# The last full tile of a gather moved to the head of the next pass, and score chunks interleaved with transposes

**Profile.** How to read it: one execution, slowest core, us unless ns; L and a number is a source line. 1 busy time by engine, 2 the same in 40 slices (tenths; PEclk the granted TensorE clock), 3 DMA queues, 4 the chain that set the end, 5 groups by cost and what they waited for, 6 DMA issues and landing times. The chain is left out here.

```text
span 14324.7 us, 127441 instructions
## 1 busy us (share of the span) xinstructions
PE 9013.3 (63%) x33792; PEld 5752.2 (40%) x33792; DVE 8973.5 (63%) x27112; ACT 5477.8 (38%) x12847; POOL 8160.7 (57%) x8204
## 2 busy tenths in 40 slices
PE   5754456676657666676667766676666766443376
PEld 3432223453435433454334433454334444332254
DVE  2266664667756676667856676666756677666623
ACT  1123332445434443444434443344424444333321
POOL 0037774677547673677636774577736776577700
PEclk6575556555765567555765557555675557555566
DMA  0012222222122212222122222122122221222210
GB/s 17 3 41 56 60 54 62 62 66 62 43 64 68 66 49 52 62 68 63 48 57 64 64 60 59 49 68 67 50 56 59 67 64 40 70 72 67 55 37 9
DMA packets 839532, 787.77 MB, mean 55 GB/s; under 512 B 627218, under 2 KB 672115, under 8 KB 838724
## 3 DMA queue, kind: packets, MB, share of 16 engines
q0 software_dynamic: 262400, 537.92, 14.3%
q1 hardware_dynamic: 576358, 241.20, 7.1%
HBM read 688.05 MB, written 90.49 MB: 54 GB/s over the span
## 5 line engine op out<-in xcount | busy, mean ns | idle before, releaser
L1710 POOL DMA_INDIRECT rows<-in_k_table,gidx x8192 | 8153.0, 995 | 5428.9 <-issue 2423.6
L1695 ACT ACTIVATE rows<-rows,wnow 128x128 f32<-128x128 f32 x8192 | 2575.5, 389 | 1569.3 <-DMA rows<-in_k_table,gidx 1555.1
L725 PE MATMUL psum<-kT,qT 64*128 64x512 f32 (+11 forms) x2880 | 1649.4, 835 | 743.9 <-DVE part_max L827 664.7
L827 DVE CUSTOM_DVE_ANT_0 probs<-psum,strip 128x512 f32<-128x512 f32 (+5 forms) x1440 | 755.1, 543 | 1704.1 <-PE psum L725 1696.0
L738 PE MATMUL psum<-sb_c_ident,probs 128*128 128x128 f32 (+2 forms) x4320 | 1072.0, 381 | 626.6 <-ACT turned_probs L797 395.5
L797 ACT COPY turned_probs<-psum 128x512 f32<-128x512 f32 (+3 forms) x1152 | 545.3, 473 | 2066.5 <-PE psum L738 2064.8
L1828 DVE TENSOR_REDUCE kv_tile<-rows 128x128 f32<-128x1152 f32 x512 | 1080.9, 2111 | 313.3 <-ACT rows L1695 173.0
L738 PEld LDWEIGHTS psum<-sb_c_ident,probs 128*128 128x128 f32 (+2 forms) x4320 | 685.9, 208 | 1428.9 <-issue 999.0
L1831 DVE TENSOR_REDUCE rows<-rows 128x128 f32<-128x1024 f32 x512 | 969.2, 1893 | 273.0 <-ACT rows L1695 147.3
L752 PE MATMUL psum<-v_h,turned_probs 128*128 128x65 f32 x4608 | 977.2, 375 | 126.7 <-DVE y_h L857 125.5
L752 PEld LDWEIGHTS psum<-v_h,turned_probs 128*128 128x128 f32 x4608 | 961.1, 301 | 153.3 <-issue 127.4
(11 more groups left out here) (447 smaller groups left out, 14519.7 us busy)
## 6 DMA issues: line engine op xcount, KB each, us to landing
rows<-in_k_table,gidx POOLq DMA_INDIRECT x8192, 2.5
dram_kv<-kv_tile SPq DMA_DIRECT2D x64, 512.0 KB
q_h<-dram_q SPq DMA_DIRECT2D x128, 256.0 KB
k_h<-dram_kv SPq DMA_DIRECT2D x128, 256.0 KB
dram_qpk<-qpkT SPq DMA_DIRECT2D x32, 576.0 KB
qt<-dram_qpk SPq DMA_DIRECT2D x72, 256.0 KB
dram_y<-y_h SPq DMA_DIRECT2D x64, 288.0 KB
y_all<-dram_y SPq DMA_DIRECT2D x8, 2304.0 KB, 11.0
```

What stands on the lines that cost most here:

```text
L725: nc.tensor.matmul(psum[0:rows, r:r + b - a], qT[part, tile(t)], kT[part, a:b], start=True, stop=True).then_inc(*scored.up())
L827: nc.vector.tensor_tensor_reduce(hb.probs[p % 2][0:rows, a:b], psum[0:rows, r:r + b - a], mask, 1.0, LOWEST, ALU.add, ALU.max, accum_out=h ...
L1695: ins = nc.scalar.activation(row(n, k), row(n, k), ACT.Copy, scale=wnow[:, t % 2, h, n % 4 * 4 + k:n % 4 * 4 + k + 1])
L1710: nc.gpsimd.indirect_dma_start(out=row(n, k), out_offset=None, in_=io["k_table"], in_offset=bass.IndirectOffsetOnAxis(ap=gidx[:, t % 2, h, ...
```

**Timings so far.**

| what | us |
|---|---|
| median of 3 executions | 14334.05 (14331.37 to 14341.07) |
| the profiled execution: time, span | 14326.5, 14324.7 |
| TensorE matmul (PE) busy | 9013.3 (63% of the span) |
| VectorE (DVE) busy | 8973.5 (63%) |
| GpSimd (POOL) busy | 8160.7 (57%) |
| ScalarE (ACT) busy | 5477.8 (38%) |
| 16 DMA engines, mean | 55 GB/s |

**Task.**

```python
q = (x @ Wq).reshape(b, n, HEADS, DIM) * DIM ** (-0.5)
kv_scores, indices = _pk(x, Wq_pk, pk_keys)          # top 16 of 64 + 64 keys, softmax
ind = indices + offsets[None, None, :, None]
k = jnp.einsum('bnhk,bnhkd->bnhd', kv_scores, keys_table[ind])
v = jnp.einsum('bnhk,bnhkd->bnhd', kv_scores, values_table[ind])
sim = jnp.where(causal, jnp.einsum('bihd,bjhd->bhij', q, k), neg)
out = jnp.einsum('bhij,bjhd->bhid', jax.nn.softmax(sim, axis=-1), v)
return out.transpose(0, 2, 1, 3).reshape(b, n, HEADS * DIM) @ Wo
```

**Change tried.** The gather lane of a pass no longer gathers its own last full tile (tile 7). It leaves it to the next pass, where this kept tile is gathered first, from the indices and weights that are still in their buffers, while the search of job 0 runs; then come tiles 0 to 6 of the pass's own sample (0 to 7 in the last pass that has a gather lane). The number of gathered rows is the same. The back lane, which reads the keys and values of the kept tile's sample, is now emitted after that tile's step (`kept_tile`, with its nominal clock set to 220 times 0.87), its first loads wait for the tile's store (`kept`), and its nominal cost is scaled by 0.87 (`BACK_SHARE`). A gather step has a nominal cost of 5.75 in place of 5.4. In `attention`, TensorE now makes one score chunk of the next tile, then one group of transposes of the present tile, in turn, and ScalarE places the next exponential after more of the fetches.

```diff
 FRONT_BYTES = 39 * 1024 + 512
-FRONT_SHARE, BACK_SHARE = 1.0, 1.0
+FRONT_SHARE, BACK_SHARE = 1.0, 0.87
+KEPT_WAIT = 220.0
 
...
 
-                def score(p):
-
-                    t, rows = TILES[p], rows_in(p)
-                    for c, (a, b) in enumerate(CHUNKS[p]):
-                        n = first_chunk[p] + c
-                        if n >= SB:
-                            pe.wait_ge(*maxed(n - SB + 1))
-                        r, part = R + n % SB * 512, slice(n % halves * hd, (n % halves + 1) * hd)
-                        nc.tensor.matmul(psum[0:rows, r:r + b - a], qT[part, tile(t)], kT[part, a:b],
-                                         start=True, stop=True).then_inc(*scored.up())
+                def score(p, c):
+
+                    t, rows, (a, b) = TILES[p], rows_in(p), CHUNKS[p][c]
+                    n = first_chunk[p] + c
+                    if n >= SB:
+                        pe.wait_ge(*maxed(n - SB + 1))
+                    r, part = R + n % SB * 512, slice(n % halves * hd, (n % halves + 1) * hd)
+                    nc.tensor.matmul(psum[0:rows, r:r + b - a], qT[part, tile(t)], kT[part, a:b],
+                                     start=True, stop=True).then_inc(*scored.up())
 
                 def turn(i):
...
 
-                score(0)
+                for c in range(len(CHUNKS[0])):
+                    score(0, c)
                 yield 2.0
                 for p in range(NT):
-                    if p + 1 < NT:
-                        score(p + 1)
-                    for i in range(first_group[p], first_group[p + 1]):
-                        turn(i)
-                        if i >= 1:
-                            weigh(i - 1)
+                    chunks = len(CHUNKS[p + 1]) if p + 1 < NT else 0
+                    groups = first_group[p + 1] - first_group[p]
+                    for at in range(max(chunks, groups)):
+                        if at < chunks:
+                            score(p + 1, at)
+                        if at < groups:
+                            i = first_group[p] + at
+                            turn(i)
+                            if i >= 1:
+                                weigh(i - 1)
                     yield cost(p)
...
                 yield 0.0
                 for p in range(NT):
+                    after = min(max(len(CHUNKS[min(p + 1, NT - 1)]) - 2, 0), first_group[p + 1] - first_group[p] - 1)
                     for i in range(first_group[p], first_group[p + 1]):
                         fetch(i)
-                        if i == first_group[p] and p + 1 < NT:
+                        if i == first_group[p] + after and p + 1 < NT:
                             exponential(p + 1)
                     yield 0.0
...
         JOB = 28
-        GROUPS = (NT - 1) * PKH * 4
-
-        def gather_lane(b):
+        FULL_TILES = NT - 1
+        kept_tile = [False]
+
+        def gather_lane(b, b_kept, ends):
 
             (tile_in, half_in, sims, shifted, exps, search_step, found, scaled, summed, kv_stored, stood, last_ix,
              last_rows, last_in, last_out) = mid.signals(
...
             LAST = NT - 1
-            steps = JOB + GROUPS + 6
+            order = ([(b_kept, LAST - 1)] if b_kept is not None else []) + [(b, t) for t in range(LAST if ends else LAST - 1)]
+            LEAD = JOB if b_kept is None else 0
+            GROUPS = 32 * len(order)
+            steps = LEAD + GROUPS + 6
+
+            def behind(t):
+                return 32 * (t + len(order) - (LAST if ends else LAST - 1) + 1)
 
             def row(n, k):
...
                                      ).then_inc(*tile_in.up(16))
-                    n = step - JOB - 3
+                    n = step - LEAD - 3
                     if n >= 32 and n % 32 == 0:
-                        t = n // 32 - 1
-                        sp.wait_ge(*summed(2 * PKH * (t + 1)))
-                        sp.dma_start(dram_kv[bass.ds(b, 1), t * P:(t + 1) * P].rearrange("a n h d -> (a n) (h d)"),
+                        i = n // 32 - 1
+                        of, t = order[i]
+                        sp.wait_ge(*summed(2 * PKH * (i + 1)))
+                        sp.dma_start(dram_kv[bass.ds(of, 1), t * P:(t + 1) * P].rearrange("a n h d -> (a n) (h d)"),
                                      kv_tile[:].rearrange("p h d -> p (h d)")).then_inc(*kv_stored.up(16))
                     if step == steps - 1:
...
                         nc.scalar.activation(wgt[:], wgt[:], ACT.Exp).then_inc(*exps.up())
-                    n = step - JOB - 1
+                    n = step - LEAD - 1
                     if 0 <= n < GROUPS:
-                        t, h = n // 32, n // 4 % PKH
+                        t, h = order[n // 32][1], n // 4 % PKH
                         act.wait_ge(*landed[n % 8](64 * (n // 8 + 1)))
                         for k in range(4):
...
             def pool(q7):
-                for _ in range(JOB):
+                for _ in range(LEAD):
                     yield 0.0
                 for n in range(GROUPS):
-                    t, h = n // 32, n // 4 % PKH
-                    if n % 32 == 0:
+                    t, h = order[n // 32][1], n // 4 % PKH
+                    if n % 32 == 0 and (n or b_kept is None):
                         q7.wait_ge(*found(t + 1))
                     if n >= 8 and n % 2 == 0:
                         q7.wait_ge(*summed(n // 2 - 3))
...
                     if t >= 2:
-                        dve.wait_ge(*scaled(32 * (t - 1)))
+                        dve.wait_ge(*scaled(behind(t - 2)))
+                    elif t == 1 and b_kept is not None:
+                        dve.wait_ge(*scaled(32))
                     step(nc.vector.tensor_tensor(wnow[:, t % 2], wgt[:], bc(wsum[:, 1], [P, PKH, TOPK], 2), ALU.mult))
                     nc.vector.tensor_copy(flat(gidx[:, t % 2]), flat(gidf)).then_inc(*found.up())
...
                             nc.vector.tensor_scalar(last_mix[:], headrow, last_col[:], None, ALU.mult).then_inc(*last_ix.up())
-                    n = at_step - JOB - 2
+                    n = at_step - LEAD - 2
                     if 0 <= n < GROUPS and n % 2:
-                        t, h, half = n // 32, n // 4 % PKH, n // 2
+                        i, h, half = n // 32, n // 4 % PKH, n // 2
                         dve.wait_ge(*scaled(n + 1))
                         if half:
                             dve.wait_ge(*summed(half))
                         if half % 2:
-                            if h == 0 and t:
-                                dve.wait_ge(*kv_stored(16 * t))
+                            if h == 0 and i:
+                                dve.wait_ge(*kv_stored(16 * i))
                             nc.vector.tensor_reduce(kv_tile[:, h, :], rows[:, half // 2 % 2, 8:17].rearrange("p k c -> p c k"),
                                                     AX.X, ALU.add).then_inc(*summed.up())
                         else:
                             nc.vector.tensor_reduce(rows[:, half // 2 % 2, 16, :],
...
             for _ in mid.stage(pool=pool, act=scalar, pe=tensor, dve=vector, sp=sync):
-                yield 3.6 if step < JOB else 5.4
+                if step == LEAD + 36:
+                    kept_tile[0] = True
+                yield 3.6 if step < LEAD else 5.75
                 step += 1
 
-        def heads(b):
+        def heads(b, kept):
 
             arena, hd = back.arena, C
...
             def sync(sp):
+                if kept is not None:
+                    sp.wait_ge(*kept)
                 load_keys(sp, 0)
                 load_values(sp, 0)
...
 
-        def back_lane(b):
-            yield from paced(1.9, heads(b))
+        def back_lane(b, kept):
+
+            if kept is not None:
+                while not kept_tile[0]:
+                    yield None
+                yield KEPT_WAIT
+            yield from paced(1.9, heads(b, kept))
             yield from paced(2.6, heads_out(b))
...
                 lane.restart()
+            kept_tile[0] = False
             lanes = []
             if b_front is not None:
                 lanes.append((FRONT_SHARE, front_lane(b_front)))
             if b_back is not None:
-                lanes.append((BACK_SHARE, back_lane(b_back)))
+                kept = mid.semaphore_for("kv_stored")(16) if b_mid is not None else None
+                lanes.append((BACK_SHARE if b_mid is not None else 1.0, back_lane(b_back, kept)))
             if b_mid is not None:
-                lanes.append((1.0, gather_lane(b_mid)))
+                lanes.append((1.0, gather_lane(b_mid, b_back, b_front is None)))
             merge(*lanes)
```

More of the change, by code:

```diff
@@ L1642, in sync @@
                                      kv_tile[0:1].rearrange("p h d -> p (h d)")).then_inc(*kv_stored.up(16))
-                        sp.wait_ge(*kv_stored(16 * NT))
+                        sp.wait_ge(*kv_stored(16 * (len(order) + 1)))
                     yield 0.0
@@ L1663, in tensor @@
```

(6 more changed lines are left out.)

**Outcome.** Run time went up by 2.6%.

The changed kernel takes 14707.13 us (median of 3, 14704.4 to 14709.79), where 14334.05 us were measured before: a ratio of 1.0259, with a 95% interval of 1.0236 to 1.0283. It is slower by 373 us. The profiled execution has a span of 14702.6 us.

A forecast was written before the change was run, and what follows sets the result against it. GpSimd's gather was taken to set the pace in seven passes; 490 us from their boundaries and 50 us from TensorE's waits gave 14334 - 540 = about 13795 us, predicted as 13790, 8 times in 10 between 13470 and 14060.

The forecast's parts named there:

- 490 us of gain: Seven pass boundaries: about 105 us saved at each, less 35 us given back, so seven times 70 us.
- the gather sets the pace: Seven passes with a gather lane behind another pass: GpSimd's gather bounds them, its one large wait being 180 us per boundary.
- The head: After a boundary: GpSimd only waits about 118 us for the search; the change removes this, saving about 105 us per boundary.
- I give back 35 us per pass: GpSimd's gather: waits on sums, 436.6 us over the run before, should grow; 35 us per pass allowed.
- the tail: Before a boundary: about 80 us after the last gather in which front and back finish; claimed to stay.
- The other side: Back not squeezed and held some 180 us: seven passes grow about 100 us each, time about 15000 us; slower had chance 0.05.
- Tile 7 leaves the second pass and joins the last gather pass, 182 us each, which cancels: Second and last gather passes: one loses and the other gains a tile's gather, 1454 / 8 = 182 us, net nothing.
- dealing shortens TensorE's waits on the maxima, I count 50 us: Attention on TensorE: scores and transposes in turn cut waits on the maxima, 664.7 us in all, for 50 us gained.

The follow-up runs named there:

- the kept tile alone: The changed kernel with attention put back as before (all score chunks first, next exponential after the first fetch): 14449.43 us against 14337.23 us, ratio 1.0081.
- dealing alone: The kernel before with one score chunk and one group of transposes in turn and the later exponential, gather and back placed as before: 14569.84 us, ratio 1.0165.

**Why the prediction was wrong.**

The prediction was 13790 us, faster by 544; the kernel became slower by 373. The main cause of the measured outcome is that dealing (a score chunk and a group of transposes in turn) separates score chunks that ran side by side on TensorE: dealing costs 233 us by itself and 258 us on top of the kept tile, and taking only the pairing away, with the old order kept, costs 215 us. Gathering the last tile of a pass at the head of the next, without dealing, costs the other 112 us, where 490 us of gain were forecast.

**The step "the gather sets the pace" failed.** The prediction read a wait of 180 us per boundary on GpSimd for the first search, and a last gather that ended 80 us before the barrier, as a gather that bounds the pass. With half of the gathers left out a middle pass of 1650.3 us took 1642.1 us. GpSimd was the engine with the long queue of work; what is left to set the length are the front's, the back's and the sums' instructions on TensorE, VectorE and ScalarE, each in its order of emission. Which of these it is was not tried apart: in the middle passes TensorE was busy 67% and VectorE 68%. The head itself went as forecast: the next gather started 6 us after a boundary in place of 118. But TensorE was at work in it already, and starting the gather there kept the back's work from it. Two eighths of a middle pass show this (start and end in us, length, then busy us and number of instructions of TensorE matmul, weight load, VectorE, ScalarE, GpSimd; granted clock, DMA share, GB/s). Before, the first and the last eighth:

```profile
5609.00:5815.50 206.50, 121.29 (x406) 69.69 (x407) 101.12 (x474) 54.22 (x107) 64.76 (x68) 0.64 0.28 56
...
7054.50:7261.00 206.50, 145.20 (x523) 86.99 (x521) 139.67 (x198) 84.77 (x180) 87.75 (x87) 0.79 0.18 54
```

With the kept tile alone:

```profile
5534.50:5743.60 209.10, 88.97 (x237) 48.84 (x238) 115.42 (x408) 68.63 (x176) 159.11 (x164) 0.57 0.38 79
...
6998.50:7207.70 209.20, 129.32 (x467) 77.16 (x465) 152.94 (x267) 65.89 (x138) 58.73 (x56) 0.76 0.15 43
```

GpSimd issued 96 gathers more in the first eighth, and TensorE did 32 us less, because the back isn't there yet. Over the pass GpSimd had won time that no one was short of: the middle pass became 26 us longer.

**The step "I give back 35 us per pass" failed with it.** This was to pay for the waits in which GpSimd needs a row buffer that the sums still hold. They rose by 1030 us over the run, 147 us for each of seven passes, from 813 us in two waits, of which the prediction counted one, 436.6 us. GpSimd's waits without a releaser, which now hold the tail at a boundary, rose by 515 us. Together that is more than the 1272 us that the wait for the search lost.

**The other side was seen, but missized.** The prediction said that a back held until the kept tile is stored, and not squeezed, would add 100 us to a pass. The kept tile alone added 26 us to a middle pass. With half of its gathers left out 19 of these went away. Its 128 gathers take GpSimd some 159 us (1.244 us from one to the next), and the front alone leaves TensorE short of work in that time: 89 us busy in the first eighth shown above, where it was 121. What the other 7 us are is open; a hold of the back without a kept tile, until 154 us after the boundary in place of 31, added 4 us, which is not clear of noise.

**"Tile 7 leaves the second pass and joins the last gather pass, 182 us each, which cancels" held in sign, not in size:** -131 and +78 us with the kept tile alone, a gain of 53 us. These two passes do lean on the gather: there, leaving half of the gathers out took 279 and 347 us away, and only there was moving a tile worth time.

**The step "dealing shortens TensorE's waits on the maxima, I count 50 us" had the wait right and put its price at nothing.** The wait fell from 664.7 to 185.6 us, and the same matmuls took 515 us more. The timeline of the last pass, where the back runs alone, shows how (start, us, engine, line, how many; a score chunk, one tile of queries against up to 512 keys, shows as two matmuls; only the form of the first is printed). Before, the fifth and the seventh tile of a head:

```profile
13803.57 2.07 PE L725 MATMUL psum<-kT,qT 64*128 64x512 f32 x4
13805.57 1.12 PE L738 MATMUL psum<-sb_c_ident,probs 128*128 128x128 f32 x4
13806.48 1.38 PE L752 MATMUL psum<-v_h,turned_probs 128*128 128x65 f32 x6
...
13815.20 2.07 PE L725 MATMUL psum<-kT,qT 64*128 64x512 f32 x4
```

The same two places in the changed kernel:

```profile
14116.65 2.07 PE L725 MATMUL psum<-kT,qT 64*128 64x512 f32 x2
14118.65 1.11 PE L738 MATMUL psum<-sb_c_ident,probs 128*128 128x128 f32 x4
14119.56 1.38 PE L752 MATMUL psum<-v_h,turned_probs 128*128 128x65 f32 x6
14120.87 2.08 PE L725 MATMUL psum<-kT,qT 64*128 64x128 f32 x4
...
14130.19 2.07 PE L725 MATMUL psum<-kT,qT 64*128 64x512 f32 x2
...
14133.55 1.65 PE L725 MATMUL psum<-kT,qT 64*128 64x384 f32 x2
```

And the old order with all chunks on one half of the rows, for the two places shown before the change:

```profile
13806.46 2.50 PE L725 MATMUL psum<-kT,qT 64*128 64x512 f32 x4
...
13819.38 3.35 PE L725 MATMUL psum<-kT,qT 64*128 64x512 f32 x4
```

The kernel alternates chunks between channels 0 to 63 and 64 to 127, where the same keys and queries lie twice (`part`, `halves`). All these lines ran at a granted clock of 0.50, the lower of TensorE's two levels, 1.2 and 2.4 GHz. Two neighbours took 2.07 us before, a chunk of 512 and one of 128 columns, and 2.07 us again for 512 and 384; one chunk of 512 took 2.07 us after, where four transposes on all 128 rows stand behind it. There the tile's second chunk, of 128 columns, runs beside the first of the next tile, 2.08 us for both; the chunks of 512 and 384 columns run alone, 2.07 and 1.65 us. On one half the two chunks follow each other, 2.50 us for 512 and 128 columns and 3.35 us for 512 and 384. The Trainium skill, TensorEngine Tiling (Array Packing), Key Properties, states that separate tiles of the array (here its halves of 64 rows) work independently, and their matmuls can run in parallel. The timelines agree: 2.07 us for two chunks on the two halves, against 2.50 and 3.35 us on one.

A middle pass has 24 us more with dealing alone and 25 us more without pairs, so there the lost pairs are enough to explain all of it. (The two edits do not do quite the same: of a head's 15 chunks six pairs ran side by side before; dealing leaves three, of which each has a chunk of 128 columns or fewer, and the edit without pairs leaves none.) The last pass grows by 103 us with dealing and by 68 us without pairs. There the whole attention of the back shows the rest. Before, and changed (the columns as above):

```profile
13644.40:14026.80 382.40, 318.98 (x1447) 215.51 (x1446) 84.31 (x360) 114.42 (x199) 0.00 (x0) 0.62 0.14 29
```

```profile
13924.00:14403.80 479.80, 418.81 (x1448) 262.87 (x1447) 87.69 (x360) 117.50 (x199) 0.00 (x0) 0.51 0.11 23
```

With dealing alone, and with the old order and no pairs:

```profile
13780.50:14265.00 484.50, 423.64 (x1447) 267.42 (x1447) 87.62 (x360) 117.47 (x199) 0.00 (x0) 0.50 0.11 23
```

```profile
13797.00:14252.40 455.40, 410.13 (x1446) 273.33 (x1446) 87.77 (x360) 114.50 (x199) 0.00 (x0) 0.53 0.13 26
```

TensorE isn't waiting longer: 382.4 - 319.0 = 63 us without a matmul before, 479.8 - 418.8 = 61 us after. It is busy for 100 us more, at a mean granted clock of 0.51 of full speed in place of 0.62. So in the last pass taking the pairs away costs about two thirds of what dealing costs. The attention with dealing alone is 29 us longer than without pairs: 16 us more without a matmul (61 against 45) and 13 us more busy, at a clock of 0.50 against 0.53. Neither half of these 29 us was tried apart, nor how much of the two thirds is the clock.

**What to carry to other kernels.**

An engine that waits at the head of a stage is worth filling only if its work sets the stage: leave half of that work out and see whether the stage gets shorter, before moving any of it. Instructions that stand next to each other in TensorE's order may be sharing the array; look for a pair of matmuls that takes no longer than one of them alone, and keep such neighbours together when interleaving to hide a wait. A wait that falls is no gain by itself; set it beside the busy time of the same instructions.

**What the runs showed of the hardware that was not expected.**

In the back's attention of the last pass, TensorE's granted clock rose from 0.50 (1.2 GHz) to full speed (2.4 GHz) in the second half of a head before the change. Just before, TensorE had run a pair of chunks of 512 and 384 columns and four transposes back to back, and begun to weigh the values; some 10 us later, behind 2 us in which it was busy for 1.06, the clock fell, and stood at 0.51 for 2 us. Windows of 2 us, kernel before:

```profile
13816.50:13818.50 2.00, 2.00 (x8) 1.25 (x6) 1.08 (x3) 0.14 (x1) 0.00 (x0) 0.50 0.00 0
13818.50:13820.50 2.00, 1.55 (x13) 1.23 (x14) 0.26 (x3) 1.65 (x3) 0.00 (x0) 0.92 0.03 8
13820.50:13822.50 2.00, 1.12 (x8) 0.29 (x5) 1.06 (x3) 0.00 (x0) 0.00 (x0) 1.00 0.00 0
...
13826.50:13828.50 2.00, 1.06 (x11) 0.89 (x10) 1.24 (x5) 0.89 (x3) 0.00 (x0) 1.00 0.00 0
13828.50:13830.50 2.00, 1.49 (x9) 1.16 (x10) 0.00 (x0) 0.80 (x2) 0.00 (x0) 0.64 0.00 0
13830.50:13832.50 2.00, 2.00 (x18) 1.56 (x16) 0.00 (x0) 0.25 (x1) 0.00 (x0) 0.51 0.00 0
```

In the changed kernel it stayed at 0.50 through the whole head that was read, with TensorE busy all but 6 us of 60. Taking the pairs away alone lowered the mean clock of this attention from 0.62 to 0.53, so in this pass lost pairs cost twice: the chunks that follow each other take longer, and less of the pass runs at full clock. Why pairs go with more full clock is open. The last pass of the six kernels whose attention puts all scores first and in pairs took between 695 and 718 us, though its work is the same in all of them; a difference of 23 us in it is not explained by anything in this study.
